# Moving the gate products, the expert scales, the last unrouted rows and the first low parts in a fused vision tower with experts

## The edit

Five things move. Part 1 of a group's gate products goes behind the next group's position scores, part 0 ahead of the content scores, and both sums move from the bank of the position scores to free columns of the banks of the content scores; VectorE takes the logits after the position scores. The expert scales, before at the end of the tower, are worked out during its last step. The last group's unrouted rows and their store move from the tower into `place`. In `place` the high parts of the first weights come from the raw weights in one pass on ScalarE, and GpSimd makes no low parts there. VectorE makes these low parts at the start of `experts` with `split`, which it already uses for the other weights:

```diff
--- before.py
+++ after.py
@@ -373,7 +373,7 @@
         work2 = buf("work2", [P, 2, TPG])
         spread = buf("spread", [P, 3, TPG])
         gate_scale = buf("gate_scale", [P, 2, TPG])
-        kept = buf("kept", [P, 3, TPG])
+        kept = sb["kept"]
         halves = buf("halves", [P, 2, TPG, 2 * EXPERTS])
         logits = buf("logits", [P, TPG, EXPERTS])
         gate_exp = buf("gate_exp", [P, TPG, EXPERTS])
@@ -422,7 +422,7 @@
 
             return (bd_ps if c < 2 else turn_ps)[:, c % 2, 0:GTOK]
 
-        gate_ps = bd_ps[:, :, 0:TPG * IMAGES]
+        gate_ps = ac_ps[:, :, GTOK:GTOK + TPG * IMAGES]
 
         @block.tensor
         def _(pe):
@@ -476,15 +476,19 @@
                                  wT_hi[:, c, :], wT_lo[:, c, :], c == 0, c == DC - 1)
                 last.then_inc(s["qk_mm"], 1)
 
-            def expert_peaks():
-
-                pe.wait_ge(s["expert_peaked"], 1)
-                pe.transpose(turn_ps[0:EXPERTS, 0, 0:P], expert_peak[:], ident[:]).then_inc(s["expert_peaks_mm"], 1)
-                pe.wait_ge(s["expert_peaked"], 3)
-                pe.matmul(turn_ps[:, 1, 0:EXPERTS], sb["ones"][0:EXPERTS, :], peak_diag[:], start=True, stop=True).then_inc(s["expert_peaks_mm"], 1)
+            def expert_peaks(part):
+
+                if part == 0:
+                    pe.wait_ge(s["expert_peaked"], 1)
+                    pe.transpose(ac_ps[0:EXPERTS, 0, 0:P], expert_peak[:], ident[:]).then_inc(s["expert_peaks_mm"], 1)
+                else:
+                    pe.wait_ge(s["expert_peaked"], 3)
+                    pe.matmul(ac_ps[:, 1, 0:EXPERTS], sb["ones"][0:EXPERTS, :], peak_diag[:], start=True, stop=True).then_inc(s["expert_peaks_mm"], 1)
 
             def gate(g, part):
 
+                if part == 0:
+                    hold_until(pe, [(s["logits_read"], g)], pe_passed)
                 x_hi, x_lo = ((wT_hi, wT_lo), (attnT_hi, attnT_lo))[part]
                 for c in range(DC):
                     for half in (x_hi, x_lo):
@@ -499,8 +503,8 @@
             def position_scores(g, bank, last):
 
                 if bank == 0:
-                    hold_until(pe, [(s["qk_ready"], 2 * DC * g + DC), (s["logits_read"], g),
-                                    (s["x_scaling"], X_STEPS * g + X_STEPS + 1)][:2 if last else 3], pe_passed)
+                    hold_until(pe, [(s["qk_ready"], 2 * DC * g + DC),
+                                    (s["x_scaling"], X_STEPS * g + X_STEPS + 1)][:1 if last else 2], pe_passed)
                 for t in range(TPG):
                     for n in (2 * bank, 2 * bank + 1):
                         at = (t * 2 + n % 2) * 2 * IMAGES
@@ -577,12 +581,19 @@
                     query_key(i, e)
                     if not last and e == 2:
                         patch_bounds(i + 1)
+                    if last and e in (1, 2):
+                        expert_peaks(e - 1)
+                if last:
+                    pe.wait_ge(s["expert_peaked"], 4)
                 position_scores(i, 0, last)
                 position_scores(i, 1, last)
+                if not first:
+                    gate(i - 1, 1)
                 query_key(i, DC + 1)
                 query_key(i, DC + 2)
                 query_key(i, DC + 3)
                 values(i, (0,))
+                gate(i, 0)
                 content_scores(i, 0)
                 content_scores(i, 1)
                 values(i, (1, 2))
@@ -592,11 +603,9 @@
                 if not last:
                     tokenize(i + 1, False, (2,))
                 project(i, last, (0, 1))
-                gate(i, 0)
                 if not last:
                     turn_u(i + 1, False)
                 project(i, last, (2,))
-                gate(i, 1)
 
             patch_bounds(0)
             tokenize(0, True, (0, 1, 2))
@@ -605,7 +614,7 @@
             with pe.Fori(1, GROUPS - 1) as i:
                 step(i, False, False)
             step(GROUPS - 1, False, True)
-            expert_peaks()
+            gate(GROUPS - 1, 1)
 
 
         @block.scalar
@@ -721,10 +730,10 @@
                 dve.wait_ge(s["piece_peaked"], GROUPS)
                 link(dve.reduce_max(expert_peak[:], row_peaks[:].rearrange("p (e k) -> p e k", k=PIECES), AX.X))
                 dve.wait_ge(s["expert_peaks_mm"], 1)
-                link(dve.reduce_max(top_peak[:], turn_ps[0:EXPERTS, 0, 0:P], AX.X))
+                link(dve.reduce_max(top_peak[:], ac_ps[0:EXPERTS, 0, 0:P], AX.X))
                 link(dve.tensor_scalar(peak_diag[:], ident[0:EXPERTS, 0:EXPERTS], top_peak[:], None, ALU.mult))
                 dve.wait_ge(s["expert_peaks_mm"], 2)
-                link(dve.tensor_copy(expert_peak[:], turn_ps[:, 1, 0:EXPERTS]))
+                link(dve.tensor_copy(expert_peak[:], ac_ps[:, 1, 0:EXPERTS]))
                 link(dve.tensor_scalar(exponent[:, 0, :], expert_peak[:].bitcast(I32), 23, None, ALU.arith_shift_right))
                 link(dve.tensor_scalar(exponent[:, 1, :], exponent[:, 0, :], LEAST_EXPONENT, -23, ALU.max, ALU.add))
                 link(dve.tensor_scalar(exponent[:, 0, :], exponent[:, 1, :], -1, 245, ALU.mult, ALU.add))
@@ -895,15 +904,17 @@
                         dve.bn_aggr(mv2[:, t, :], stats2[:, t, :]).then_inc(s["stats2_ready"], 1)
 
             def step(i, first, last):
-                if not first:
-                    take_logits(i - 1)
                 piece_peak(i)
+                if last:
+                    expert_scales()
                 if not last:
                     patch_peaks(i + 1)
                     patch_scales(i + 1)
                 if not last:
                     patches_lo(i + 1, 0)
                 position_scores(i)
+                if not first:
+                    take_logits(i - 1)
                 if not last:
                     patches_lo(i + 1, 1)
                 if not first:
@@ -944,7 +955,6 @@
                 step(i, False, False)
             step(GROUPS - 1, False, True)
             take_logits(GROUPS - 1)
-            expert_scales()
             gate_logits(GROUPS - 1)
             gate_choice(GROUPS - 1)
             rank(GROUPS - 1)
@@ -1000,7 +1010,7 @@
                     pool.tensor_scalar(resid[:, t, :], h[:, t, :], scale_sum[:, t:t + 1], shift[:, 0, t:t + 1],
                                        ALU.mult, ALU.add).then_inc(s["resid_ready"], 1)
 
-            def unrouted(g):
+            def unrouted(g, rows_too):
 
                 hold_until(pool, [(s["gate_p"], g + 1), (s["h2_stored"], 16 * g + 16)], pool_passed)
                 pool.tensor_tensor(kept[:, 0, :], coef2[:, 0, :], xf[:, :, D], ALU.mult).then_inc(s["kept_work"], 1)
@@ -1008,7 +1018,7 @@
                 hold_until(pool, [(s["kept_work"], 3 * g + 2)], pool_passed)
                 pool.tensor_scalar(kept[:, 1, :], kept[:, 0, :], 1.0, None, ALU.add).then_inc(s["kept_work"], 1)
                 hold_until(pool, [(s["kept_work"], 3 * g + 3)], pool_passed)
-                for t in range(TPG):
+                for t in range(TPG if rows_too else 0):
                     pool.tensor_scalar(resid[:, t, :], resid[:, t, :], kept[:, 1, t:t + 1], kept[:, 2, t:t + 1],
                                        ALU.mult, ALU.add).then_inc(s["outd_ready"], 1)
 
@@ -1032,7 +1042,7 @@
                 step(i, False, False)
             step(GROUPS - 1, False, True)
             coefficients2(GROUPS - 1)
-            unrouted(GROUPS - 1)
+            unrouted(GROUPS - 1, False)
 
 
         @block.sync
@@ -1104,7 +1114,6 @@
             step(GROUPS - 1, False, False)
             store_h2(GROUPS - 1)
             store_normed(GROUPS - 1)
-            store_unrouted(GROUPS - 1)
 
 
 def place(nc, io, sb):
@@ -1135,37 +1144,35 @@
         lane_row = buf("lane_row", [P, 2, SIDES, SETS, P], F16)
         slot_hot = buf("slot_hot", [P, 2, SETS, SLOT_TILES, SIDES], F16)
         code = buf("code", [P, 2, SLOT_TILES])
-        w_up = buf("w_up", [P, 2, DC, D])
         base_ps = ctx.enter_context(nc.psum_tensor("base_ps", [P, D], F32))
         table_ps = ctx.enter_context(nc.psum_tensor("table_ps", [P, (SETS + 1) // 2, D], F32))
-        chain, total_ready, base_mm, table_mm, rows_set, lanes_hot, lanes_coded, slots_hot, raw_scaled = (
-            sem(n) for n in "chain total_ready base_mm table_mm rows_set lanes_hot lanes_coded slots_hot raw_scaled".split())
+        chain, total_ready, base_mm, table_mm, rows_set, lanes_hot, lanes_coded, slots_hot, last_rows = (
+            sem(n) for n in "chain total_ready base_mm table_mm rows_set lanes_hot lanes_coded slots_hot last_rows".split())
 
         def in_turns(x):
 
             return x.rearrange("p (s g i) -> p i g s", s=SIDES, g=SETS)
 
-        w_raw, w_hi, w_lo = sb["w_raw"], sb["w_hi"], sb["w_lo"]
+        w_raw, w_hi, resid, kept = sb["w_raw"], sb["w_hi"], sb["resid"], sb["kept"]
         block = ctx.enter_context(nc.Block())
 
         @block.sync
         def _(sp):
             sp.wait_ge(sb["xf_stored"], 16 * GROUPS)
```

(27 more changed lines are left out.)

## What the kernel has to compute

```python
def _L0_attn_ref(w, Wqkv, Wr, Wo, ln_gamma, ln_beta, r_w_bias, r_r_bias):
    wn = _layer_norm(w, ln_gamma, ln_beta)
    heads = jnp.einsum('ibd,ed->ibe', wn, Wqkv)
    q_h, k_h, v_h = jnp.split(heads, 3, axis=-1)
    ...
    AC = jnp.einsum('ibnd,jbnd->ijbn', q_h + r_w_bias, k_h)
    BD = _rel_shift(jnp.einsum('ibnd,jnd->ijbn', q_h + r_r_bias, r_k))
    attn_prob = jax.nn.softmax((AC + BD) * scale, axis=1)
    attn_vec = jnp.einsum('ijbn,jbnd->ibnd', attn_prob, v_h)
    return w + jnp.einsum('ibe,de->ibd', attn_vec, Wo)

def _L0_ffn_ref(x, switch_w, switch_b, expert_w, expert_b):
    xf = x.reshape(N, D)
    probs = jax.nn.softmax(xf @ switch_w.T + switch_b, axis=-1)
    route_probs = jnp.max(probs, axis=-1)
    routes = jnp.argmax(probs, axis=-1)
    pos = ...          # place of the token among those of its expert
    keep = pos < capacity
    y = jnp.einsum('ecd,efd->ecf', buf, expert_w) + expert_b[:, None, :]
    out = jnp.where(keep[:, None], gathered, xf) * route_probs[:, None]
    return out.reshape(B, S, D)

h = _L0_tok_ref(x, L0_tok_w, L0_tok_b, 16)
h = h + _L0_attn_ref(_layernorm(h), ...)
h = h + _L0_ffn_ref(_layernorm(h), ...)
```

## Baseline

| what | value |
|---|---|
| time, median of 3 runs | 3188.39 us (3186.59 to 3188.52) |
| the profiled execution's own time | 3189.34 us |
| its span in the profile | 3187.6 us |
| busy: TensorE, VectorE, ScalarE, GpSimd | 3064.8, 2180.4, 1242.8, 1041.5 us |
| TensorE busy in one tower step, 1185.7 to 1237.6 us | 51.82 of 51.90 us |
| last instruction of the tower on GpSimd: three unrouted tiles from 2580.57 us | 2.28 us |
| stage `place`, 2583.7 to 2626.4 us: VectorE busy | 39.63 of 42.70 us |
| idle of VectorE before its first instruction in `experts` | 9.06 us |
| span of `experts` with the rows there, 2634 to 3187 us: TensorE busy | 536.27 of 553.00 us |

### Its profile

One profiled execution on the slowest core, in us unless ns is written; L12 is line 12 of the kernel. 1 busy time (PEld: TensorE's weight loads), 2 busy tenths in 40 slices (PEclk: granted clock), 3 DMA queues, 4 the chain that ended last, 5 costly groups with the idle time before them and its releaser, 6 DMA issues. The chain is left out here.

```text
span 3187.6 us, 77100 instructions
## 1 busy us (share of the span) xinstructions
PE 3064.8 (96%) x29520; PEld 1728.7 (54%) x29520; DVE 2180.4 (68%) x3902; ACT 1242.8 (39%) x1915; POOL 1041.5 (33%) x1874
## 2 busy tenths in 40 slices
PE   4999999999999999999999999999999939999998
PEld 3555555555555555555555555555555525555554
DVE  5576667676666666666767666666667576777776
ACT  2434343444444343434344444444343442222221
POOL 1132222222222223122222222222313226776776
PEclk8999999999999999999999999999999979999999
DMA  4122231313132222223131313132222226257222
GB/s 167 57 92 102 74 118 69 108 69 108 69 108 74 103 81 95 95 82 112 69 113 69 108 69 108 71 105 78 98 92 84 74 116 211 57 171 253 64 64 69
DMA packets 148762, 312.54 MB, mean 98 GB/s; under 512 B 37773, under 2 KB 38413, under 8 KB 146161
## 3 DMA queue, kind: packets, MB, share of 16 engines
q1 hardware_dynamic: 109296, 259.40, 23.1%
q0 software_dynamic: 39424, 52.57, 5.3%
HBM read 219.17 MB, written 178.96 MB: 125 GB/s over the span
## 5 line engine op out<-in xcount | busy, mean ns | idle before, releaser
L431 PE MATMUL turn_ps<-wT_hi,qkv_hi_sb 128*128 128x384 f16 x1536 | 502.4, 327 | 4.7 <-DVE wT_lo L781 1.2
L432 PE MATMUL turn_ps<-wT_lo,qkv_hi_sb 128*128 128x384 f16 x1536 | 501.6, 327 | 0.0
L433 PE MATMUL turn_ps<-wT_hi,qkv_lo_sb 128*128 128x384 f16 x1536 | 501.6, 327 | 0.0
L431 PE MATMUL wide_ps<-tok_hi_sb,x_hi 128*128 128x512 f16 x864 | 328.6, 380 | 3.5 <-DVE x_lo L760 3.5
L432 PE MATMUL wide_ps<-tok_lo_sb,x_hi 128*128 128x512 f16 x864 | 328.0, 380 | 0.0
L433 PE MATMUL wide_ps<-tok_hi_sb,x_lo 128*128 128x512 f16 x864 | 328.0, 380 | 0.0
L638 ACT ACTIVATE kT_sb<-turn_ps,qkv_b_sb,down_sb 64x384 f32<-64x384 f32 x384 | 256.1, 667 | 97.9 <-PE turn_ps L433 94.0
L1006 POOL TENSOR_TENSOR kept<-coef,xf_sb 128x3 f32<-128x3 f32 x48 | 9.3, 194 | 855.1 <-DVE xf_sb L817 855.1
L1385 PE MATMUL prod<-w_hi_sb,xT_hi 128*128 128x512 f16 x704 | 267.3, 380 | 0.2 <-DVE xT_lo L1337 0.2
L1386 PE MATMUL prod<-w_lo_sb,xT_hi 128*128 128x512 f16 x704 | 267.3, 380 | 0.0
L1387 PE MATMUL prod<-w_hi_sb,xT_lo 128*128 128x512 f16 x704 | 267.3, 380 | 0.0
(11 more groups left out here) (230 smaller groups left out, 6084.1 us busy)
## 6 DMA issues: line engine op xcount, KB each, us to landing
x_raw_sb<-in_patches SPq DMA_DIRECT2D x144, 384.0 KB, 5.0
token_rows<-xf_sb SPq DMA_DIRECT2D x48, 774.0 KB, 5.8
token_rows<-resid_sb SPq DMA_DIRECT2D x48, 768.0 KB, 3.6
out_rows<-resid_sb SPq DMA_DIRECT2D x48, 768.0 KB, 4.0
shift_scratch<-bd SPq DMA_DIRECT2D x48, 384.0 KB, 2.3
bd<-shift_scratch SPq DMA_DIRECT2D x192, 96.0 KB, 2.2
piece<-in_expert_pieces SPq DMA_DIRECT2D x48, 341.5 KB, 3.2
w_raw_sb<-in_expert_wT SPq DMA_DIRECT2D x16, 1024.0 KB, 6.6
```

What stands on the lines that cost most here:

```text
L431: pe.matmul(out, a_hi, b_hi, start=first, stop=False)
L432: pe.matmul(out, a_hi, b_lo, start=False, stop=False)
L433: return pe.matmul(out, a_lo, b_hi, start=False, stop=last)
```

## Timing with the edit

New time over old: 0.9937, so faster.

The changed kernel takes 3166.76 us (median of 4 runs, 3165.61 to 3169.04) against 3188.45 us of the kernel before (4 runs, 3186.59 to 3189.28): 21.7 us less, a ratio of 0.9937 with a 95% interval of 0.9925 to 0.995 (the quotient of the two medians alone is 0.9932). 3165 us were forecast.

The account below looks back on a forecast made before the run. TensorE was taken to bound the tower, VectorE the stretch between tower and experts. 3188.4 - 16.5 (gate products) - 7 (hand-over and small instructions) = 3165 us, 8 times in 10 between 3155 and 3176 us.

Parts of the forecast that it names:

- The tower: In each tower step, gate products next to the score products cost 0.35 us less; over 48 steps, 16.5 us.
- the loop's turn: In the tower step, part of the second gate part's 0.69 us, expected to stay; no size of its own.
- the turned tokens and their low parts: In the tower, these were to keep enough slack to follow; no size given.
- The end of the tower: At the hand-over, without last unrouted rows and store, and with earlier expert scales, VectorE starts 2.7 us sooner.
- VectorE's small instructions in `place`: In `place`, without GpSimd's subtraction, six instructions of 6.2 us together come to 1.8 us: 4.4 us.
- The first low parts on VectorE: Before the first expert rows, eight low parts of 0.7 us fit into VectorE's 9.06 us of idling.
- The feared case: In mid-step VectorE takes logits too late for gate products: 1 us a step costs 48 us, giving 3213 us.

## Afterwards

### Why the prediction was right in its time, and where its steps missed

The main cause of the 21.7 us is that the gate products, 64 narrow ones of 32 columns in every step of the tower, no longer stand between 128-column products. With that part alone the kernel took 3172.77 us against 3187.18 us, 14.4 us less or two thirds of the gain, and its step 51.53 us as against 51.86 us. The rest comes from the hand-over between tower and experts.

**The tower, forecast at 16.5 us, measured at 16.0 us in the traces and 14.4 us as a change by itself.** The size was right, but by luck in part: two misses of about 0.3 us a step, of opposite sign, nearly cancel. (The forecast's own sum has a slip too: 48 steps of 0.35 us are 16.8 us, not 16.5 us.)

- The forecast took 0.35 us a step for entering and leaving the narrow form and held back a share for the loop's turn, which was to stay. It did not stay: from the last product of the output projection to the next query product it is 0.21 us now, the matmul's own pitch. Part 1, the products over the attention result, took 0.69 us at its old place and adds 0.34 us at its new one; part 0, those over the normalised tokens, took 0.54 us and adds 0.31 us. That is 0.58 us, and the transposes became 0.06 us shorter.
- The forecast said that the turned tokens and their low parts would keep enough slack. They did; it did not look at what else VectorE delivers, the peaks of the next group's patches. With part 1 gone from the end of the step, TensorE would reach the small product that reads them (for the patch bounds) 0.69 us sooner, and VectorE's peaks came only about 0.2 us sooner after the last output projection. So TensorE waits 0.24 us, and starts 0.14 us after the peaks end where it had 0.38 us; the distance behind the product grew by 0.08 us. With this product moved one query product back, the step fell to 51.21 us and the kernel to 3154.51 us, 0.41% below the changed kernel. So by the rows 0.64 us were won in each step and 0.32 us given back at once; the steps show 0.33 us net.

The Trainium skill states in "TensorEngine Tiling (Array Packing)", section "Key Properties", that a change of tiling mode drains TensorE. The trace agrees: a 32-column product behind a 128-column one starts 0.09 to 0.10 us later than the pitch, ahead of both gate parts and of both kinds of scores, and the first f32 score product behind the last f16 gate group, both of 32 columns, starts after 0.05 us with no such delay.

**The end of the tower, forecast at 2.7 us, measured at 3.1 us.** VectorE's wait for the other engines fell from 2.97 to 0.32 us. The rest, about 0.5 us, is the expert scales: before, VectorE worked on them while GpSimd made the gate's coefficients, so they were worth little.

**VectorE's small instructions in `place`, forecast at 4.4 us, measured at 4.3 us.** The forecast's reason was that these instructions, of 144 elements each, were slow only while GpSimd subtracted to make the low parts of the first weights, and it holds. The six instructions fell from 6.21 to 1.52 us, 4.7 us; 0.34 us went back because one VectorE instruction with two inputs (2.90 instead of 2.56 us) now runs beside GpSimd's last unrouted rows. With the low parts put back on GpSimd, six of VectorE's instructions took 1.07 to 1.15 us again, until GpSimd's end, 4.5 us after ScalarE's. GpSimd is held up in turn: its first two unrouted tiles took 0.81 and 0.77 us, the third, beside VectorE's instruction with two inputs, 3.06 us, to 0.65 us after that instruction's end:

```profile
2566.19 3.06 POOL L1190 TENSOR_SCALAR resid_sb<-resid_sb,kept_sb 128x512 f32<-128x512 f32 x1
```

The Trainium skill says in "SBUF — State Buffer", section "SBUF: two separate sides", that VectorE and GpSimd share a port pair as an exclusive lock: VectorE needs it when its instruction runs in a two-port mode, or reads two inputs from SBUF while GpSimd reads SBUF too, and whoever starts first holds it for a whole instruction while the other blocks. The trace agrees: the slow instructions follow one another every 1.11 us, and one of GpSimd's takes 9.06 / 8 = 1.13 us; the reduction with one input beside them keeps its 2.55 us. In which mode VectorE's slow instructions with one input ran, no run here shows.

**The first low parts on VectorE, forecast as free: in the profiled executions the stretch behind the index was 3.2 us longer.** The low parts do fit into VectorE's idle time: done at 2608.88 us, first rows at 2611.04 us. But the completion of the first four of the eight also releases the next weight load of 1 MB, and that now falls at 2606.47 us, beside the second gather of rows (2606.36 us) instead of ahead of the first. The second rows came 8.7 us after their issue, TensorE stood still for 4.7 us after its first transposes, and its first product started 13.0 us after the index of the rows was ready instead of 9.9. With the load held until the second gather had landed, its rows came after 5.2 us and the first product after 9.5 us; but the median of that kernel, 3165.97 us, can't be told from 3166.76 us. That the load delays the rows is shown in the trace; how much of the 3.2 us an ordinary execution loses is open, because single executions scatter by nearly as much. The unchanged code behind the index took 561.2 us in the kernel before and 559.4 us with the gate products alone moved; the changed code took 564.4 us, and 561.5 us with the product for the patch bounds moved back. Part of that scatter is TensorE's granted clock. After the idle time ahead of the first rows it is 0.50 (1.2 GHz) in every one of these traces, where a product takes 0.43 us instead of 0.22; it rose to 1.00 (2.4 GHz) after twelve products in the changed kernel and also with the load held, after about six in the kernel before and with the patch product moved back, and after fewer than three with the gate products alone moved. Six products more at the lower clock are an estimated 6 x 0.21 = 1.3 us.

The sum was 23.5 us against 21.7 us measured, within the range of 3155 to 3176 us. The feared case, a wait for the logits in mid-step, did not come: TensorE has no gap ahead of part 0 beyond the 0.09 us of the form. The wait came at another place of the same engine, ahead of the product for the patch bounds. With that product moved back the kernel took 3154.51 us, just below that range: the unforeseen wait is part of why the time came out as forecast.

### What to carry to other kernels

Put small products of a narrow form directly beside others of that form: in this kernel each way in costs 0.09 us and each way out about as much (0.15 us in mid-step from the start of the last gate group to that of the next product, of which 0.04 us are the group's own), and that counts where TensorE has no other hole. When work leaves a stretch of the bounding engine, go through every later wait of that engine, not only the one that the moved work fed: what comes earlier now may meet a producer that had just enough slack, and a product that is needed late can often be moved back by one place. Work that moves to an idle engine takes its completion signals along; look at what they release, above all loads, and at which small urgent transfers they will then run beside.

### What the runs showed of the hardware

- A 144-element VectorE instruction of 0.23 us takes 1.07 us while GpSimd subtracts 128x512 tiles; it goes at GpSimd's pace of one instruction each. In the other direction, of GpSimd's three `tensor_scalar` tiles the two that started ahead of VectorE's 2304-element product of two tensors took 0.81 and 0.77 us, and the third 3.06 us: it ended only after that product had.
- The way out of a 32-column stretch costs more where the loop turns behind it (0.29 us from the start of the last gate group of four to the next product) than in mid-step (0.15 us), and behind 128-column products the turn adds nothing to the pitch of 0.21 us. Why was not tried.
- A 1 MB load on the hardware queue stretched an indirect gather of rows issued 0.11 us before it from 5.2 to 8.7 us, issue to use.
- After idle time, TensorE's granted clock stayed at 0.50 for fewer than three to twelve 128x512 products in executions of the same stage.
